# Feed-forward weight splits moved from the attention steps into the expert tiles, in pieces of 128 columns

### Which function is being tuned?

```python
x = x + tanh(g_xattn[0]) * L0_xattn(layernorm(x), ctx, ctx)          # 16 heads, 64 keys
x = x + tanh(g_ffn[0])   * L0_ffn(layernorm(x), ...)                 # 8 experts of 176, top 2, + shared of 704
x = x + tanh(g_xattn[1]) * L1_xattn(layernorm(x), ctx, ...)          # 16 heads, RMS-normed q and k
x = x + tanh(g_ffn[1])   * L1_ffn(layernorm(x), w_gate, w_up, w_down)

def L1_ffn(x, w_gate, w_up, w_down):                                 # width 256, hidden 1024
    gate, up = x @ w_gate.T, x @ w_up.T
    return (silu(gate) * up) @ w_down.T
```

### What does the change do?

Six chunks instead of four are split in the expert tiles. ScalarE copies a whole chunk in tiles 0, 6, 12, 18, 24 and 30; GpSimd subtracts a sixth of a chunk, 128 columns, in each of the tiles 0 to 35, behind the tile's scatter. `stage` is used as two buffers by turns, so that a chunk can be loaded while the one before it is being split; the attention steps 1 and 2 split the last two chunks whole. Chunks 4 and 5 have a new home in memory, and three semaphores are merged into others with counts adjusted.

```diff
+PIECES = 6
+SOON = 6
...
-        w_hi = [sb(f"w_hi{c}", [P, CHUNK], F32R, rf if c < NC1 // 2 else rg) for c in range(NC1)]
+        homes = [rf] * 4 + [r6] * (SOON - 4) + [rg] * (NC1 - SOON)
+        w_hi = [sb(f"w_hi{c}", [P, CHUNK], F32R, homes[c]) for c in range(NC1)]
...
+        def staged(c):
+            return c % 2 if c < SOON else 0
...
# SyncE
-                wait(sp, done("w1_lo"), c)
-                sp.dma_start(stage[:, 0], ffn_w[:, c * CHUNK:(c + 1) * CHUNK]).then_inc(done("w1_in"), 16)
+                if c == 1:
+                    sp.wait_ge(done("w0_lo1"), 4)
+                wait(sp, done("w1_lo"), PIECES * (c - 1 if c < SOON else c))
+                sp.dma_start(stage[:, staged(c)], ffn_w[:, c * CHUNK:(c + 1) * CHUNK]).then_inc(done(f"w1_in{staged(c)}"), 16)
             weights_in(0)
+            weights_in(1)
             for m in range(PAIRS):
                 slots_in(m)
-                if m >= 7 and m % 4 == 3 and m // 4 < NC1 // 2:
-                    weights_in(m // 4)
-            weights_in(NC1 // 2)
+                if m >= 8 and m % 3 == 2 and m // 3 < SOON:
+                    weights_in(m // 3)
+            weights_in(SOON)
...
# ScalarE, attention step i
-                if 1 <= i <= NC1 // 2:
-                    split1(NC1 // 2 + i - 1)
+                if 1 <= i <= NC1 - SOON:
+                    split1(SOON + i - 1)
# ScalarE, expert tile i
-                if i % 8 == 2 and i // 8 < NC1 // 2:
-                    split1(i // 8)
+                if i % 6 == 0 and i // 6 < SOON:
+                    split1(i // 6)
...
# GpSimd
-            def split1(c):
+            def split1(c, first=0, end=PIECES):
                 pool.wait_ge(done("w1_hi"), c + 1)
-                pool.tensor_tensor(w_lo[c][:], stage[:, 0], w_hi[c][:].bitcast(F32), ALU.subtract).then_inc(done("w1_lo"), 1)
+                at = slice(first * CHUNK // PIECES, end * CHUNK // PIECES)
+                pool.tensor_tensor(w_lo[c][:, at], stage[:, staged(c), at], w_hi[c][:, at].bitcast(F32), ALU.subtract)\
+                    .then_inc(done("w1_lo"), end - first)
...
             for i in range(FIT):
                 rows_out(i)
-                if i % 8 == 2 and i // 8 < NC1 // 2:
-                    split1(i // 8)
+                if i // 6 < SOON:
+                    split1(i // 6, i % 6, i % 6 + 1)
```

More of the change, by code:

```diff
@@ L217, in build @@
         rf, rg = [r1[0]], [region]
-        w_hi = [sb(f"w_hi{c}", [P, CHUNK], F32R, rf if c < NC1 // 2 else rg) for c in range(NC1)]
-        w_lo = [sb(f"w_lo{c}", [P, CHUNK], F32R, rf if c < NC1 // 2 else rg) for c in range(NC1)]
+        homes = [rf] * 4 + [r6] * (SOON - 4) + [rg] * (NC1 - SOON)
+        w_hi = [sb(f"w_hi{c}", [P, CHUNK], F32R, homes[c]) for c in range(NC1)]
+        w_lo = [sb(f"w_lo{c}", [P, CHUNK], F32R, homes[c]) for c in range(NC1)]
         assert rf[0] <= r1[0] + (NG - 1) * 4 * GN * 4 and rg[0] <= r1[0]
@@ L262, in left, with staged_before @@
             return bk[:, 0:D].rearrange("p (f t) -> p f t", f=2)
+        def staged(c):
+            return c % 2 if c < SOON else 0
+        def staged_before(c):
+            return sum(staged(k) == staged(c) for k in range(c))
         PARTS = ((2, 4), (4, 6), (6, 8))
@@ L320, in _ @@
             sp.dma_start(bias_sb[:], bias_qo.rearrange("(a n) d -> a n d", a=1).broadcast_to([P, 2, D])).then_inc(done("late_in"), 16)
-            sp.wait_ge(done("fill"), 1)
+            sp.wait_ge(done("preset"), 1)
             sp.dma_start(tiles_x, fill[:].unsqueeze(1).broadcast_to([P, FIT, ROW])).then_inc(done("slots_filled"), 16)
@@ L378, in _ @@
                 sp.dma_start(y_0[:, k], tokens_y[:, 0:4, k]).then_inc(done("y_0"), 16)
-            for c in range(NC1 // 2 + 1, NC1):
+            for c in range(SOON + 1, NC1):
                 weights_in(c)
@@ L465, in group @@
                     if split:
-                        wait(pe, done("w1_lo"), c + 1)
+                        wait(pe, done("w1_lo"), PIECES * (c + 1))
                     for kind, bk, freed in (("gate", bank[c % 2], "silu"), ("up", bank[2 + c % 2], "t")):
@@ L571, in pv_a @@
                 mm.then_inc(done("a_pv_ps"), 1)
-                wait(pe, done("preset"), 1)
+                wait(pe, done("preset"), 2)
                 pe.matmul(bank[3][:, :], avg[:], ctxv[:, 2 * k:2 * k + 2, :], start=True, stop=True).then_inc(done("a_m_ps"), 1)
@@ L830, in count_slots @@
             def count_slots():
-                wait(pe, done("tables"), 9)
+                wait(pe, done("tables"), 11)
                 wait(pe, done("b_route"), 2)
@@ L1109, in values_out @@
                 act.wait_ge(done("v_ps"), 2 * (k + 1))
-                act.wait_ge(done("preset"), 2)
+                act.wait_ge(done("preset"), 3)
                 for e in range(2):
@@ L1146, in _ @@
                 if i == 0:
-                    act.wait_ge(done("masks"), 2)
+                    act.wait_ge(done("tables"), 2)
                 act.activation(keys_of(i, 0), left(bank[4]).rearrange("p f (b k) -> p f b k", b=2), ACT.Copy,
@@ L1209, in split1 @@
             def split1(c):
-                act.wait_ge(done("w1_in"), 16 * (c + 1))
-                act.activation(w_hi[c][:], stage[:, 0], ACT.Copy).then_inc(done("w1_hi"), 1)
+                act.wait_ge(done(f"w1_in{staged(c)}"), 16 * (staged_before(c) + 1))
+                act.activation(w_hi[c][:], stage[:, staged(c)], ACT.Copy).then_inc(done("w1_hi"), 1)
             def step_c(i, mid=True, front=True, rest=True, out=True, fronts=()):
@@ L1473, in _ @@
         def _(dve):
-            dve.memset(fill[:], 0.0).then_inc(done("fill"), 1)
+            dve.memset(fill[:], 0.0).then_inc(done("preset"), 1)
             dve.memset(avg[:], 1.0 / SK).then_inc(done("preset"), 1)
@@ L1575, in sums_a @@
                 dve.reciprocal(a_ri[:], a_sm[:]).then_inc(done("a_ri"), 1)
-            dve.wait_ge(done("masks"), 2)
+            dve.wait_ge(done("tables"), 2)
             dve.wait_ge(done("kv_in"), 32)
@@ L1773, in slots @@
                 dve.wait_ge(done("b_cnt_ps"), 1)
-                dve.wait_ge(done("tables"), 9)
+                dve.wait_ge(done("tables"), 11)
                 link(dve.tensor_copy(r_tot[:], bank[4][:, P:2 * P].rearrange("p (t e) -> p e t", t=NT)))
@@ L1987, in _ @@
             pool.wait_ge(done("setup_in"), 32)
-            pool.tensor_tensor(quad[:], headmask[:, 0:4], headmask[:, 4:8], ALU.add).then_inc(done("masks"), 1)
-            pool.wait_ge(done("masks"), 1)
-            pool.tensor_tensor(parity[:], quad[:, 0:2], quad[:, 2:4], ALU.add).then_inc(done("masks"), 1)
+            pool.tensor_tensor(quad[:], headmask[:, 0:4], headmask[:, 4:8], ALU.add).then_inc(done("tables"), 1)
+            pool.wait_ge(done("tables"), 1)
+            pool.tensor_tensor(parity[:], quad[:, 0:2], quad[:, 2:4], ALU.add).then_inc(done("tables"), 1)
             rsqrt_a(0)
@@ L2080, in tables @@
                     .then_inc(done("tables"), 1)
-                pool.wait_ge(done("tables"), 6)
+                pool.wait_ge(done("tables"), 8)
                 pool.affine_select(out=before[:], in_=ones[:], compare_op=ALU.is_ge, fill=0.0, base=-1,
@@ L2093, in scatter @@
                 pool.wait_ge(done("slots_filled"), 16)
-                pool.wait_ge(done("tables"), 9)
+                pool.wait_ge(done("tables"), 11)
                 for t in range(NT):
```

### Where does the old version spend its time?

The page is one execution under the profiler, slowest core; times in us unless marked ns, Lnnn a source line. Parts: engine busy times, 40 slices in busy tenths (PEclk is TensorE's granted clock), DMA queues, the critical chain, the costliest instruction groups (busy, mean ns, idle before and its releaser), DMA issues. The chain is left out here.

```text
span 529.8 us, 8320 instructions
## 1 busy us (share of the span) xinstructions
PE 469.8 (89%) x2688; PEld 368.9 (70%) x2688; DVE 301.0 (57%) x657; ACT 238.9 (45%) x481; POOL 184.1 (35%) x216
## 2 busy tenths in 40 slices
PE   0888689999998999999995789998799999999995
PEld 0555467878786777777774677776588878788784
DVE  3679977854333443434347699999663453543332
ACT  0376546332325454454321688988623223323322
POOL 2774313056640554544427567863100000000000
PEclk9999789999999999999998889999999999999998
DMA  7991045542223434433157310100000000010011
GB/s 278 342 333 58 0 120 138 136 117 80 90 83 109 141 92 140 115 127 110 62 129 144 56 32 30 33 1 1 1 1 1 0 22 20 0 40 1 0 41 40
DMA packets 35126, 43.18 MB, mean 82 GB/s; under 512 B 10800, under 2 KB 29104, under 8 KB 34960
## 3 DMA queue, kind: packets, MB, share of 16 engines
q1 hardware_dynamic: 30112, 27.83, 18.6%
q0 software_dynamic: 4272, 12.49, 8.2%
q10 hardware_dynamic: 704, 2.38, 1.2%
HBM read 26.05 MB, written 16.63 MB: 81 GB/s over the span
## 5 line engine op out<-in xcount | busy, mean ns | idle before, releaser
L1448 DVE TENSOR_TENSOR h_sb<-s_sb,wide 128x512 f32<-128x512 f32 x32 | 22.0, 688 | 69.1 <-PE wide L405 54.3
L2104 POOL DMA_INDIRECT rows_y<-y_e,target x39 | 37.5, 963 | 66.4 <-ACT y_e L1297 65.4
L1037 ACT ACTIVATE s_sb<-wide 128x512 f32<-128x512 f32 x32 | 19.1, 598 | 79.9 <-PE wide L405 79.9
L864 PE MATMUL wide<-wx,xe 128*128 x156 | 53.0, 462 | 1.3 <-ACT xe L1284 1.3
L403 PE MATMUL wide<-f_xt,w_hi 128*128 128x512 f32 (+1 forms) x128 | 51.4, 401 | 0.5 <-DVE f_xt L1397 0.5
L405 PE MATMUL wide<-f_xt,w_lo 128*128 128x512 f32 (+1 forms) x128 | 50.0, 391 | 0.0
L404 PE MATMUL wide<-f_xt,w_hi 128*128 128x512 f32 (+1 forms) x128 | 49.9, 390 | 0.0
L2097 POOL DMA_INDIRECT slots_x<-xn,slot x32 | 31.3, 979 | 39.4 <-DVE slot L1791 22.4
L1259 ACT ACTIVATE s_sb<-wide 128x512 f32<-128x512 f32 x24 | 14.4, 598 | 58.9 <-PE wide L405 44.6
L864 PEld LDWEIGHTS wide<-wx,xe 128*128 128x128 f32 x156 | 29.1, 190 | 12.4 <-issue 2.6
L403 PE MATMUL wide<-xt,ws_hi 128*128 128x512 f32 x88 | 35.3, 401 | 0.6 <-DVE s_sb L1718 0.6
(11 more groups left out here) (238 smaller groups left out, 1214.0 us busy)
## 6 DMA issues: line engine op xcount, KB each, us to landing
slots_x<-fill SPq DMA_DIRECT2D x1, 5070.0 KB, 24.9
x_in<-slots_x SPq DMA_DIRECT2D x19, 260.0 KB, 2.8
stage<-in_ffn_w SPq DMA_DIRECT2D x8, 384.0 KB, 3.4
x_sb<-rows_y POOLq DMA_DIRECT2D x6, 512.0 KB, 7.7
stage<-in_moe_w SPq DMA_DIRECT2D x6, 384.0 KB, 8.7
wx<-in_moe_w SPq DMA_DIRECT2D x10, 128.0 KB, 2.5
ctxv<-in_ctx_v ACTq DMA_DIRECT2D x1, 1024.0 KB, 7.9
y<-rows_y SPq DMA_DIRECT2D x2, 512.0 KB, 5.1
```

The lines of the kernel that those rows point to most:

```text
L864: mm = pe.matmul(bank[i % 2][:, 0:GU], xe[:, i % 3, kk * P:(kk + 1) * P], wx[:, bass.ds(at_expert[i] + kk * GU, GU)], start=kk == 0, stop= ...
L1037: act.activation(s_sb[:, c % 2, :], bank[c % 2][:, :], ACT.Silu).then_inc(done(p + "silu"), 1)
L1448: dve.tensor_tensor(h_sb[:, c % 2, :], s_sb[:, c % 2, :], bank[2 + c % 2][:, :], ALU.mult) .then_inc(done(p + "t"), 1)
L2104: pool.indirect_dma_start(out=rows_y, out_offset=bass.IndirectOffsetOnAxis(ap=target[:, i:i + 1], axis=0), in_=y_e[:, i % 4, :], in_offset ...
```

### How fast was the old version?

| quantity | value |
|---|---|
| median of 3 runs | 533.76 us |
| the profiled execution's own time | 531.58 us |
| its span | 529.8 us |
| TensorE busy, whole span | 469.8 us (89%) |
| GpSimd busy, whole span | 184.1 us (35%) |
| expert stage, in the trace | about 161 to 268 us |
| TensorE busy in 170 to 180, 180 to 190 us | 9.62, 10.00 us |
| `w_hi` copy, 128 x 768, ScalarE | 0.83 us each |
| `w_lo` subtraction, 128 x 768, GpSimd | 1.82 us each |
| addition, 128 x 512, GpSimd (line 2044) | 1.28 us each |
| scatter of one tile's rows, GpSimd (line 2104) | 0.96 us each |
| `weight` column of one tile, DVE (line 1805) | 0.15 us in most tiles |

### What was expected?

The prediction took TensorE to set the pace in the expert stage, busy 9.6 to 10 us of every 10. It summed 533.76 - 2.6 (tiles) + 0.4 (ScalarE's first copy) to about 531.5 us, range 529.8 to 533.9.

### What happened to the run time?

Change in run time: -0.37%.

| | kernel before | changed kernel |
|---|---|---|
| median (17 runs each) | 532.66 us | 530.98 us |
| ratio of the times, 95% interval | | 0.9963 (0.9945 to 0.998) |
| span of the profiled execution | 529.8 us | 529.1 us |
| TensorE / GpSimd busy over the span | 469.8 / 184.1 us | 471.6 / 192.2 us |
| expert stage: start of the first to start of the last transpose of hidden units (line 877, after: 891) | 165.66 to 262.84: 97.18 us | 166.52 to 261.54: 95.02 us |

The changed kernel is 0.37% faster, about 2.0 us (0.0037 x 532.66), with an interval from 1.1 to 2.9 us. The expert stage alone is 2.16 us shorter.

The account below looks back on a forecast made before the run.

Parts of the forecast that it names:

- The gain in the tiles: Expert stage: a whole-chunk split costs about 0.66 us in four of 39 tiles; the 2.6 us should come back nearly whole.
- The slack of about 1.15 us: Expert tile with a split: of the 1.69 us hold on DVE, which cost 0.54 us, about 1.15 us was slack.
- the piece of about 0.46 us: Expert tiles: GpSimd's subtraction of 128 columns takes about 0.46 us, estimated from 768 and 512 columns, and fits in the slack.
- The strongest way to the other side: Expert tiles: 36 pieces each delay the products by 0.12 us, 4.3 us, giving about 536 us; slower by over 0.5% had 0.09.
- The price of ScalarE's copy in tile 0: Start of expert stage: 0.83 us more on late ScalarE delays tile 1's activation and TensorE by about 0.4 us.
- Nothing from the two splits that leave attention: Attention: two of four splits vanish, counted as no gain, since steps last 9.93 us with a split and 9.94 us without.

### Why was the prediction right: the cause, term by term?

The main cause of the outcome: in the kernel before, four subtractions of 768 columns on GpSimd each held a one-column DVE operation for 1.84 us (0.15 us otherwise), and the gated product that TensorE waited for stood behind it in DVE's order; each such subtraction cost 0.66 us. With pieces of 128 columns the hold is 0.45 us and ends before it matters. The changed kernel took 530.98 us against 532.66 us, ratio 0.9963 (0.9945 to 0.998), about 2.0 us less by the ratio.

**The gain in the tiles, predicted 2.6 us: right.** It was taken as 4 x 0.66 us, from intervals of 3.03 and about 2.6 us instead of two of 2.49 us. After the change these intervals are 2.48 or 2.49 us, and the measured gain is 2.66 us. The other way round, with six whole-chunk subtractions put back into the otherwise changed kernel, the expert stage grew by 3.93 us, or 0.66 us for each, and the kernel took 535.23 us, 0.52% more than the kernel before.

**The slack of about 1.15 us, and the piece of about 0.46 us within it: the piece was right, the slack a little too large.** The slack is how far the column operation, 0.15 us by itself, can be stretched before TensorE waits. The piece took 0.46 us. With pieces of different sizes, column operations of 0.74 and 1.03 us cost nothing, so that 0.88 us (1.03 - 0.15) fit. Those of about 1.3 us, 1.15 us more than by themselves, already cost 0.12 to 0.15 us, and those of 1.84 us cost 0.68 us. So the slack lies between 0.88 and 1.15 us. The prediction took the 0.54 us that the first tile lost from the 1.69 us that the hold added; with the 0.66 us that both tiles lost it would have had 1.03 us. Pieces of 128 columns stay far below it. The strongest way to the other side, 0.12 us lost in each of 36 tiles and 536 us, did not happen: the tiles kept 2.49 us. GpSimd worked longer, 192.2 us in place of 184.1 us over the span, and that cost nothing.

**The price of ScalarE's copy in tile 0, predicted 0.4 us: the place was right, the size was 0.50 us.** The first two intervals went from 1.91 and 2.49 us to 2.35 and 2.55 us. The second of these was not in the sum. With the copy ahead of the tiles they were 1.92 and 2.48 us, and the stage 0.50 us shorter; the whole kernel's time, ratio 0.9977 (0.9947 to 1.0008) to the kernel before, was too uncertain to show it.

**Nothing from the two splits that leave attention: right.** The steps last 9.93 to 9.95 us with a split and without. With four chunks in pieces, so that attention kept all its splits, the kernel took 530.42 us, ratio 0.9958 (0.9925 to 0.9991) to the kernel before, and the stage 94.99 us (95.02 us in the changed kernel): the same gain, as far as the times can tell. Six whole chunks in the tiles relieved attention just as much and were slower. The chunks moved and the second buffer are therefore not what made the kernel faster; the cut is.

**The sum.** Tiles -2.66 us and start +0.50 us make -2.16 us, which is what the stage shows (97.18 to 95.02 us); the prediction had -2.6 + 0.4 = -2.2 us, and its two small errors cancel in part. The forecast of 531.5 us was added up from 533.76 us, a median of three runs that lies 1.1 us above the median of 17. From 532.66 us the same sum gives 530.5 us, beside the measured 530.98 us. What the runs bear out is the difference and its terms.

**What the prediction left out.** It read the delay as one behind the subtraction, without asking which DVE operations are held. In the traces those with all operands in SBUF are held (`weight`, `target`), while the product, with one operand in PSUM, takes its usual 0.33 us beside a subtraction. With the product moved ahead of the columns in the kernel before, and its whole chunks left as they were, the four tiles took 2.49 us like the others, and the kernel took 529.35 us, ratio 0.9943 (0.991 to 0.9977). One swapped pair of lines did all that the pieces did, and had no price at the start of the stage (94.51 us for the stage in place of 95.02). The section "Who interferes with whom" of the Trainium skill's page "SBUF — State Buffer" says that DVE instructions with two inputs in SBUF contend with a GpSimd instruction that reads SBUF, and those with at most one such input (outside some faster modes) do not, and that the one that loses blocks until the other's whole instruction is done. The 1.84 and 0.33 us agree with it. Which of the two was issued first can't be told from the profile's starts: in the kernel with eleven subtractions of different sizes, three held operations start 0.27 to 0.28 us ahead of the subtraction that they end with.

**Single traces.** The profiled spans differ by only 0.7 us although the stages differ by 2.16. The stage began 0.86 us later in the changed kernel's trace (166.52 for 165.66 us), and the rest of the span behind its last transpose took 267.56 for 266.96 us. In the traces of the six kernels that were timed ten times or more (before, after and four variants) that start lies between 164.52 and 166.61 us and that rest between 266.31 and 268.67 us, in no order that follows from their edits. A difference of 2 us is read from the stage and from the many runs, not from two spans. The lead of the changed kernel in the chain of waits was 1.30 us at the last transpose (262.84 against 261.54). It grew to 3.21 us at DVE's first operation on the rows read back (276.59 against 273.38), since the last scatter of the stage landed after 2.40 us in place of 4.24. At an attention step it was 2.08 us (315.48 against 313.40). One part of the rest is the granted clock of TensorE, the third column from the end, PEclk, after the change:

```profile
367.00:374.00 7.00, 4.52 (x38) 3.40 (x39) 7.00 (x14) 4.98 (x8) 1.28 (x1) 0.91 0.01 2
374.00:381.00 7.00, 6.46 (x41) 4.95 (x40) 3.28 (x5) 4.14 (x8) 1.28 (x1) 0.84 0.00 0
...
374.00:376.00 2.00, 2.00 (x8) 1.72 (x7) 1.97 (x3) 1.72 (x4) 0.00 (x0) 0.50 0.00 0
```

In the kernel before it was 1.00 in both of the long stretches (the columns ahead are sums of busy time and counts by engine; clock, DMA share and GB/s come last). The last line shows where it fell: 0.50 is the lower of the clock's two levels, 1.2 instead of 2.4 GHz. TensorE had been busy 0.93 and 0.95 us of each 2 us from 368 to 372 us; at the same steps of the kernel before it was busy 0.94 and 1.01 us of each 2 us (370 to 374 us), and its clock stayed at 1.00. There the lead of the changed kernel in the chain shrinks from 2.06 us (355.25 against 353.19, an attention step) to 1.08 us (379.55 against 378.47, the first copy of the feed-forward stage). Whether the change has a part in where the clock falls was not tried.

### What carries over to other kernels?

When a tiny DVE operation lasts as long as a GpSimd one beside it, look at what stands behind it in DVE's order: the loss is the hold less the slack of that work, so cutting GpSimd's operation below the slack and moving the needed work ahead are both cures. The second was the cheaper here, by 0.51 us of the expert stage; the whole kernels' times don't tell the two apart. Estimate the slack from the tile that was hurt (what the hold adds, less the delay), and check it on the interval between the same instruction of successive tiles, which shows 0.1 us where the total time can't. Work moved from one stage to another pays only where its first place was on the path: compare a step that has it with one that lacks it.

### What did the runs show of the hardware?

- A DVE operation on one column with both inputs in SBUF lasted 0.74, 1.03, 1.30 and 1.84 us beside GpSimd subtractions of 0.73, 1.01, 1.28 and 1.82 us; DVE's product with one input in PSUM took 0.33 us beside one of 1.82 us. Alone, the two column operations take 0.15 and 0.21 us. Beside GpSimd's scatter without a subtraction they keep these times (0.15 us at 182.83 us in the kernel with pieces of different sizes).
- The held operation need not start second: one that the profile starts at 210.44 us, 0.28 us ahead of a GpSimd subtraction of 1.55 us, ended with it, after 1.84 us; two more (200.35 and 241.09 us) did the same. GpSimd's scatter had ended at 210.69 us, and a scatter alone did not hold such an operation. GpSimd's starts are rough in a profile, so the subtraction may have begun earlier than shown; why the operation was held from its start is open.
- The last scatter of the expert stage took 2.40 us in three traces and 4.08 to 4.45 us in four, from GpSimd's start to its landing. In this chain that is worth almost as much as the whole change. It was 4.24 us before and 2.40 after, 2.40 with four chunks in pieces and with pieces of different sizes, 4.08 with six whole chunks, 4.34 with the first copy ahead of the tiles and 4.45 with the two DVE operations swapped. With one trace of each kernel it is open whether the edits have a part in it, and so whether it has a part in the measured 2.0 us. The swapped kernel was no slower for its 4.45 us (ratio 0.9943).
